# Attention with two softmax axes: block transfers on ScalarE's queue, larger row transfers, keys and queries in ten pieces

### Which function is being tuned?

```python
q = einsum('oc,bchw->bohw', Wq, x) + bq      # 64 channels; k likewise
v = einsum('oc,bchw->bohw', Wv, x) + bv      # 512 channels
e_h = einsum('bchw,bcgw->bhwg', q, k)        # column energies, diagonal masked
e_w = einsum('bchw,bchv->bhwv', q, k)        # row energies
attn = softmax(concatenate([e_h, e_w], -1), -1)
out = gamma * (einsum('bcgw,bhwg->bchw', v, attn[..., :H])
               + einsum('bchv,bhwv->bchw', v, attn[..., H:])) + x
```

### Which lines change?

Four things are changed. For the blocks in the attention passes, ScalarE issues the load of x, the stores of values and the store of keys and queries; the other blocks stay with SyncE. Sums and x move in 12 transfers of eight rows for each channel tile, where there were 24 of four. The kept keys and queries are loaded in ten pieces of 384 KB, one in every second unit of the last column pass, where there was one of 3840 KB. In the passes SyncE issues the load for a later unit, then what is due of stores and loads of the sums.

```diff
+    YR = 2 * R
+    NY = H // YR
+    KQ_PIECES = 10
...
-            def load_kq(b):
-
-                for r in range(NU):
-                    landed(b - 1, CT - 2, r)
-                sp.wait_ge(kq_stored, b * HELD * 16)
-                sp.dma_start(flat(kq_of(b))[:, 0:HELD * BP], keys_queries[b, :, 0:HELD * BP]).then_inc(kq_loaded, 16)
+            def load_kq(b, j):
+
+                if j == 0:
+                    for r in range(NY):
+                        landed(b - 1, CT - 2, r)
+                    sp.wait_ge(kq_stored, b * HELD * 16)
+                some = slice(j * (HELD // KQ_PIECES) * BP, (j + 1) * (HELD // KQ_PIECES) * BP)
+                sp.dma_start(flat(kq_of(b))[:, some], keys_queries[b, :, some]).then_inc(kq_loaded, 16)
...
             def store_y(b, ct, r):
-                sp.wait_ge(att_kept, b * UNITS + ct * 2 * NU + NU + r + 1)
-                sp.dma_start(out[b, ct * P:(ct + 1) * P, r * R:(r + 1) * R, :],
-                             sum_of(b, ct)[:, r * R:(r + 1) * R, :]).then_inc(out_stored[r], 16)
+                sp.wait_ge(att_kept, b * UNITS + ct * 2 * NU + NU + (r + 1) * (YR // R))
+                sp.dma_start(out[b, ct * P:(ct + 1) * P, r * YR:(r + 1) * YR, :],
+                             sum_of(b, ct)[:, r * YR:(r + 1) * YR, :]).then_inc(out_stored[r], 16)
...
                 for k in range(UNITS):
                     ct, u = divmod(k, 2 * NU)
                     rows, u = divmod(u, NU)
-                    began = blocks_before(ct, rows, u) if more else []
-                    for i in began:
-                        load_x(next_n + i + 2)
                     if k + AHEAD < UNITS:
                         load_values(first + k + AHEAD)
-                    if rows and u >= 1:
-                        store_y(b, ct, u - 1)
-                    if not rows and u == 0 and ct:
-                        store_y(b, ct - 1, NU - 1)
-                    if not rows and 0 < ct < CT - 1:
-                        landed(b, ct - 1, u)
-                        load_y(b, ct + 1, u)
-                    if more and not rows and ct == CT - 1 and u == GAP // 2 - 1:
-                        load_kq(b + 1)
-                    for i in began:
-                        store_values(next_n + i)
-                        store_kq(next_n + i)
+                    r, rest = divmod(u, YR // R)
+                    if rest == 0 and rows and r:
+                        store_y(b, ct, r - 1)
+                    if rest == 0 and not rows and ct and r == 0:
+                        store_y(b, ct - 1, NY - 1)
+                    if rest == 1 and not rows and 0 < ct < CT - 1:
+                        landed(b, ct - 1, r)
+                        load_y(b, ct + 1, r)
+                    if rest == 1 and not rows and more and ct == CT - 1 and 0 < r <= KQ_PIECES:
+                        load_kq(b + 1, r - 1)
...
@@ ScalarE, block(n) @@
                 b, i = divmod(n, NB)
+                mine = b and i >= PASS_FIRST
+                if mine:
+                    load_x(act, n + 2)
                 if n + 1 < B * NB:
                     split(n + 1)
                 act.wait_ge(v_mm[0], n + 1)
                 act.wait_ge(v_stored[0], n * 16)
                 nc.scalar.activation(v_out[0][:, :], ps[:, V_BANK, 0:C], ACT.Copy).then_inc(v_kept[0], 1)
+                if mine:
+                    store_values(act, n, 0)
                 act.wait_ge(kq_mm, n + 1)
...
                 nc.scalar.activation(kq, ps[:, KQ_BANK + n % 2, 0:BP],
                                      ACT.Identity, bias=bkq[:, 0:1], scale=1.0).then_inc(kq_kept, 1)
+                if mine:
+                    store_values(act, n, 1)
+                    store_kq(act, n)
```

More of the change, by code:

```diff
@@ L53, in cross_attention @@
     HELD = NB - PER_CT
+    YR = 2 * R
+    NY = H // YR
+    KQ_PIECES = 10
     assert H == W and NB * BP == H * W and UNITS % SLOTS == 0 and PASS_FIRST + PER_CT * CT == NB
-    assert 4 * RW <= 3 * R * P and CT % 2 == 0 and NCH == 12 and NG % 2 == 0
+    assert 4 * RW <= 3 * R * P and CT % 2 == 0 and NCH == 12 and NG % 2 == 0 and HELD % KQ_PIECES == 0
     with ExitStack() as ctx:
@@ L152, in cross_attention @@
         y_loaded = [sem(f"y_loaded{p}") for p in range(2)]
-        out_stored = [sem(f"out_stored{r}") for r in range(NU)]
+        out_stored = [sem(f"out_stored{r}") for r in range(NY)]
         def chunk_of(e, c):
@@ L166, in held, with load_x, store_values, store_kq @@
             return max(b - 1, 0) * HELD + (min(i + 1, HELD) if b else 0)
+        def load_x(eng, n):
+            b, i = divmod(n, NB)
+            if b == B:
+                return
+            if n >= 2:
+                eng.wait_ge(x_hi_done, n - 1)
+                eng.wait_ge(x_lo_done, n - 1)
+            eng.dma_start(x_in[n % 2][:, :, :],
+                         x[b].rearrange("(t p) h w -> p t (h w)", p=P)[:, :, i * BP:(i + 1) * BP]
+                         ).then_inc(x_loaded[n % 2], 16)
+        def store_values(eng, n, t):
+            b, i = divmod(n, NB)
+            eng.wait_ge(v_kept[t], n + 1)
+            eng.dma_start(values[b].rearrange("t n c -> n t c")[i * BP + t * P:i * BP + (t + 1) * P, :, :],
+                          v_out[t][:, :].rearrange("p (t c) -> p t c", t=CT)).then_inc(v_stored[t], 16)
+        def store_kq(eng, n):
+            b, i = divmod(n, NB)
+            if b and i < HELD:
+                eng.wait_ge(kq_kept, n + 1)
+                eng.dma_start(keys_queries[b, :, i * BP:(i + 1) * BP], kq_out[:, :]).then_inc(kq_stored, 16)
         block_ = ctx.enter_context(nc.Block())
@@ L220, in load_y @@
             def load_y(b, ct, r):
-                sp.dma_start(sum_of(b, ct)[:, r * R:(r + 1) * R, :],
-                             x[b, ct * P:(ct + 1) * P, r * R:(r + 1) * R, :]
+                sp.dma_start(sum_of(b, ct)[:, r * YR:(r + 1) * YR, :],
+                             x[b, ct * P:(ct + 1) * P, r * YR:(r + 1) * YR, :]
                              ).then_inc(y_loaded[(b + ct) % 2], 16)
             def store_y(b, ct, r):
-                sp.wait_ge(att_kept, b * UNITS + ct * 2 * NU + NU + r + 1)
-                sp.dma_start(out[b, ct * P:(ct + 1) * P, r * R:(r + 1) * R, :],
-                             sum_of(b, ct)[:, r * R:(r + 1) * R, :]).then_inc(out_stored[r], 16)
+                sp.wait_ge(att_kept, b * UNITS + ct * 2 * NU + NU + (r + 1) * (YR // R))
+                sp.dma_start(out[b, ct * P:(ct + 1) * P, r * YR:(r + 1) * YR, :],
+                             sum_of(b, ct)[:, r * YR:(r + 1) * YR, :]).then_inc(out_stored[r], 16)
             sp.dma_start(wv_raw, wv_t.rearrange("(t p) o -> p t o", p=P)).then_inc(params_in, 16)
@@ L236, in _ @@
             sp.dma_start(diag[:, :], diag_d).then_inc(params_in, 16)
-            load_x(0)
-            load_x(1)
+            load_x(sp, 0)
+            load_x(sp, 1)
             for n in range(NB):
-                load_x(n + 2)
-                store_values(n)
+                load_x(sp, n + 2)
+                for t in range(2):
+                    store_values(sp, n, t)
                 if n == 2:
                     sp.wait_ge(lo_split, 2)
-                    for r in range(NU):
+                    for r in range(NY):
                         load_y(0, 0, r)
@@ L253, in block @@
                     if more:
-                        load_x(next_n + i + 2)
-                        store_values(next_n + i)
-                        store_kq(next_n + i)
+                        load_x(sp, next_n + i + 2)
+                        for t in range(2):
+                            store_values(sp, next_n + i, t)
+                        store_kq(sp, next_n + i)
                 if b:
-                    for r in range(NU):
+                    for r in range(NY):
                         landed(b - 1, CT - 1, r)
@@ L277, in _ @@
                     rows, u = divmod(u, NU)
-                    began = blocks_before(ct, rows, u) if more else []
-                    for i in began:
-                        load_x(next_n + i + 2)
                     if k + AHEAD < UNITS:
                         load_values(first + k + AHEAD)
-                    if rows and u >= 1:
-                        store_y(b, ct, u - 1)
-                    if not rows and u == 0 and ct:
-                        store_y(b, ct - 1, NU - 1)
-                    if not rows and 0 < ct < CT - 1:
-                        landed(b, ct - 1, u)
-                        load_y(b, ct + 1, u)
-                    if more and not rows and ct == CT - 1 and u == GAP // 2 - 1:
-                        load_kq(b + 1)
-                    for i in began:
[L293 to L296, removed]
+                    r, rest = divmod(u, YR // R)
[8 more added lines that the diff above has]
+                        load_kq(b + 1, r - 1)
+                store_y(b, CT - 1, NY - 1)
+            for r in range(NY):
                 landed(B - 1, CT - 1, r)
@@ L334, in energies @@
                 if b:
```

(6 more changed lines are left out.)

### Where does the old version spend its time?

One profiled execution on the slowest core, in us unless ns is written; L12 is line 12 of the kernel. 1 busy time (PEld: TensorE's weight loads), 2 busy tenths in 40 slices (PEclk: granted clock), 3 DMA queues, 4 the chain that ended last, 5 costly groups with the idle time before them and its releaser, 6 DMA issues.

```text
span 4471.2 us, 68493 instructions
## 1 busy us (share of the span) xinstructions
PE 4181.4 (94%) x27296; PEld 3848.1 (86%) x27296; DVE 2137.5 (48%) x3220; ACT 1175.4 (26%) x1827; POOL 500.0 (11%) x300
## 2 busy tenths in 40 slices
PE   8998999999997999989999899998999899995999
PEld 6897988888887898888889798897988888885999
DVE  2246444564446644465445644456444564447333
ACT  2254111531115311162114411154111531116000
POOL 0005000230003200032000500004000220005000
PEclk9999999999998999999999999999999999998555
DMA  6535898648984499855996569954898649972675
GB/s 180 153 87 159 256 276 262 203 136 255 275 270 160 138 280 285 261 167 155 291 307 208 156 210 287 276 188 152 260 277 257 197 134 274 287 252 98 176 230 177
DMA packets 1103894, 967.06 MB, mean 216 GB/s; under 512 B 67040, under 2 KB 1028448, under 8 KB 1102688
## 3 DMA queue, kind: packets, MB, share of 16 engines
q1 hardware_dynamic: 1103584, 962.70, 71.7%
HBM read 632.92 MB, written 329.52 MB: 215 GB/s over the span
## 4 chain that ended last, share of the span: by engine, by line
PE 80%; DMA 9%; DVE 4%; SPq 3%; ACT 2%; issue 1%; POOL 1%; POOLq 0%; ACTq 0%; DVEq 0%
PE ps L317 33%; PE ps L379 29%; PE ps L325 8%; DMA ring<-values 7%; PE ps L348 6%; PE ps L342 3%; SPq L221 2%; DVE e_col L578 1%; DVE e_col L586 1%; DMA x_in<-x_dram 1%; PE ps L369 1%; DMA values<-v_out 1%; DVE x_lo L527 1%; SPq L218 1%; ACT e_row L474 1%
## 5 line engine op out<-in xcount | busy, mean ns | idle before, releaser
L317 PE MATMUL ps<-w_hi,x_hi 128*128 128x512 f32 x2304 | 951.5, 413 | 110.9 <-DVE x_lo L527 110.9
L317 PE MATMUL ps<-w_lo,x_hi 128*128 128x512 f32 x2304 | 925.6, 402 | 0.0
L317 PE MATMUL ps<-w_hi,x_lo 128*128 128x512 f32 x2304 | 924.0, 401 | 0.0
L379 PE MATMUL ps<-e_col,ring 96*128 96x96 f32 x6144 | 817.3, 298 | 58.0 <-DMA ring<-values 56.8
L379 PEld LDWEIGHTS ps<-e_col,ring 96*128 96x128 f32 x6144 | 798.7, 214 | 69.4 <-DMA ring<-values 67.5
L379 PE MATMUL ps<-e_row,ring 96*128 96x96 f32 x6144 | 798.2, 295 | 19.8 <-DMA ring<-values 19.5
L379 PEld LDWEIGHTS ps<-e_row,ring 96*128 96x128 f32 x6144 | 784.2, 211 | 26.5 <-DMA ring<-values 25.7
L598 DVE SCALAR_TENSOR_TENSOR sums<-ps,gamma_bv,sums 128x384 f32<-128x384 f32 x768 | 474.2, 617 | 507.5 <-PE ps L379 507.5
L595 DVE TENSOR_TENSOR sums<-ps,sums 128x384 f32<-128x384 f32 x768 | 428.3, 558 | 477.9 <-PE ps L379 477.9
L535 DVE COPY v_out<-ps 128x512 f32<-128x512 f32 x288 | 198.9, 691 | 932.5 <-PE ps L317 932.5
L317 PEld LDWEIGHTS ps<-w_hi,x_hi 128*128 128x128 f32 x2304 | 453.6, 197 | 199.9 <-issue 112.3
(11 more groups left out here) (52 smaller groups left out, 3434.1 us busy)
## 6 DMA issues: line engine op xcount, KB each, us to landing
ring<-values SPq DMA_DIRECT2D x1536, 192.0 KB, 4.2
x_in<-x_dram SPq DMA_DIRECT2D x288, 512.0 KB, 5.7
values<-v_out SPq DMA_DIRECT2D x576, 256.0 KB, 2.8
sums<-x_dram SPq DMA_DIRECT2D x768, 192.0 KB, 4.7
out_dram<-sums SPq DMA_DIRECT2D x768, 192.0 KB, 4.1
keys_queries<-kq_out SPq DMA_DIRECT2D x210, 128.0 KB, 2.6
sums<-keys_queries SPq DMA_DIRECT2D x7, 3840.0 KB, 12.2
sums<-wv_t_dram SPq DMA_DIRECT2D x1, 1024.0 KB, 5.5
```

The source lines that it names most:

```text
L317: mm = nc.tensor.matmul(ps[:, V_BANK + t, 0:C], v[p][:, k, at], w[:, k, :], start=(i == 0), stop=(i == 3 * KT - 1))
L379: mm = nc.tensor.matmul(ps[:, bank, r * W:(r + 1) * W], ring[0:H, s, r, :], a[:, u * R + r, :], start=True, stop=True)
```

### What were the times without the change?

| | |
|---|---|
| time, median of 3 | 4456.73 us (4450.58 to 4461.44) |
| profiled execution: time / span | 4473.03 us / 4471.2 us |
| mean granted TensorE clock | 0.924 |
| TensorE busy | 4181.4 us (94%) |
| VectorE / ScalarE busy | 2137.5 us (48%) / 1175.4 us (26%) |
| ring load: number, KB each, median us from issue to landing | 1536, 192.0, 4.2 |
| load of kept keys and queries: the same | 7, 3840.0, 12.2 |
| SyncE's queue, stopped at the stores of values (L187) for ScalarE / VectorE | 1002.9 us / 635.2 us |

### What happened to the run time?

New time over old: 1.031, so slower.

The kernel after takes 4590.03 us (median of 4, 4559.98 to 4600.15) against 4454.0 us (median of 4) of the kernel before beside it: ratio 1.031, 95% interval 1.0275 to 1.0344. It is slower by about 136 us, where 4405 us had been forecast. The profiled execution has a span of 4598.2 us against 4471.2 us, and a mean granted clock of 0.914 against 0.924. One of the four runs of the kernel after was granted 0.924, like the profiled run of the kernel before, and still took 4559.98 us against 4473.03 us: the clock is a part of the loss and not the whole.

The account below looks back on a forecast made before the run. TensorE was taken to set the time, waiting in the passes for the ring, 76.3 us in all. Gains of 25 + 23 + 4 = 52 us gave 4405 us, between 4355 and 4465.

Parts of the forecast that it names:

- 25 us for the pieces: Loading keys and queries in ten pieces over a column pass returns most of about 30 us lost around seven single loads.
- 23 us for a SyncE that keeps up: In the passes, block transfers on another queue and half the stores of sums save half of 46 us short waits.
- 4 us for the clock: In the passes' windows the clock of 0.91 to 0.94 gains a little when stalls go; none on the last image.
- the way to the other side: ScalarE issues x in the eight-unit stretch, losing half a microsecond in each of 168: 4516 us; slower by over 0.2%, chance 0.16.

### Why was the prediction wrong?

**The main cause.** The change moved the load of x for a block's second successor from the beginning of the block into the stretch of eight units before it, and there it delays the ring loads that the end of the stretch waits for, above all the eighth unit's. With nothing but this load put into the middle of the block the changed kernel took 4400.07 us, ratio 0.9883 (0.9812 to 0.9954), against 1.031 with the load where the change has it. That is 4.3% of the time, about 190 us, or 1.1 us for each of the 168 blocks. The other way round, the kernel before with nothing but this load put after the stores of the previous block, on SyncE's queue, took 4626.71 us, ratio 1.0386 (1.0325 to 1.0447).

**The mechanism, in this kernel's times.** Each unit reads one of the six slots of a ring that SyncE loads. Eight units in a row take 7.28 us, 0.91 us each, and six of them are in the ring when a stretch begins. Where nothing is late, TensorE starts the seventh 5.33 us and the eighth 6.23 us into the stretch. Their loads can go out only as slots come free, the first 1.06 us into the stretch. The table has medians over the 161 whole stretches of each trace, in us from the start of the stretch; x is 512 KB, a ring load 192 KB. "x in mid-block" and "x early" stand for kernels in which nothing but that load was moved.

| kernel | x issued | seventh unit's load: issued, landed | eighth unit's load: issued, landed | stretches with a wait | ring waits, whole run |
|---|---|---|---|---|---|
| before | 5.9 before the start | 1.08, 4.38 | 2.05, 6.14 | 50 | 76.3 |
| after, x in mid-block | 2.87 before the start | 1.06, 4.08 | 1.95, 5.64 | 44 | 48.5 |
| before, x early on ScalarE's queue | 0.26 | 1.07, 5.35 | 2.08, 6.58 | 80 | 90.8 |
| after | 1.22 | 1.06, 4.36 | 1.95, 7.15 | 136 | 143.8 |
| after, sums by four rows | 1.22 | 1.06, 4.46 | 1.99, 7.40 | 149 | 178.9 |
| before, x early on SyncE's queue | 1.13 | 1.55, 5.78 | 2.63, 6.91 | 120 | 143.2 |

Before the change the seventh unit's load had about 1 us to spare and the eighth's 0.1 us. In the kernel after, ScalarE still has a store of values and one of keys and queries to issue when the units begin, so x goes out between the two ring loads: the seventh unit's load is not touched, and the eighth's lands 0.9 us too late. During a block, 7 us long, the ring needs nothing: that is where SyncE had put x, if only because it went through its program in order and reached the block late. The 512 KB of x are an estimated 1.6 to 2.0 us of transfer, at the 334 and 262 GB/s of two windows of 40 us in the passes before.

**The step that failed.** The prediction added up gains alone, 25 us for the pieces, 23 us for a SyncE that keeps up and 4 us for the clock; its sum has no term for the new moment at which x is loaded. That term measured about 190 us. The prediction named the mechanism, ScalarE issuing x in the stretch where the lead of five units, 4.5 us, "hardly exceeds" the landing time of 4.2 us, but as the way to the other side, with a chance of 0.16. The order of work shows without any trace that x must go there: ScalarE's part of a block begins with the load of x, and between two blocks it has only the last stores to issue first, so the load goes out just after the units start, 0.7 to 1.6 us in the trace. A lead of 4.5 us beside a landing of 4.2 us was a reason to take the late ring load as the likeliest case. The size in that rival was also too small: 0.5 us for each stretch, 84 us, where the runs show 1.1 us.

**The clock.** The part that made it larger was left out of that rival: a wait also costs clock. The mean granted clock fell from 0.924 to 0.914. Time at half clock, 1.2 GHz, is 2 x (1 - mean clock) x span, and half of it is lost: that makes 111 us more at half clock and 56 us lost; the additional idle time at the ring was 67.5 us. The traces tie the two together stretch by stretch. In the block behind a stretch, taken over its first 6.5 us, the clock was full every time where the stretch had no ring wait (111 of 111 stretches before, 25 of 25 after). Behind stretches with 1 us of waits or more it fell in 17 of 21 before and in 54 of 62 after, and behind those with shorter waits in 6 of 29 and 10 of 74.

**The ten pieces: right in size.** 25 us were counted. The pieces alone took 4420.13 us, ratio 0.9943, which is 25 us (9 to 41), and the longest ring wait fell from 7.3 to 2.2 us. The seven waits behind the single load, 36.1 us in all, went away; the short waits grew by 15.0 us, which the prediction did not have.

**A SyncE that keeps up: not borne out.** The prediction put 23 us on the blocks' transfers leaving SyncE's queue and on half the stores, as half of 46 us of short ring waits, and 4 us on the clock. With eight rows and ten pieces, but the blocks' transfers on SyncE, the kernel took 4401.65 us, ratio 0.9894 (0.9824 to 0.9964); that is 22 us below the pieces alone, but the two intervals overlap. Nor do the traces show these 22 us where the prediction put them. With the larger transfers SyncE did keep up: the sixth ring load of a stretch went out at 5.53 us instead of 6.46 us. But it landed at 11.46 us instead of 11.70 us, and the ring waits are 53.6 us against 55.2 us. What parts the two traced executions is the clock, 0.938 against 0.928: by the same reckoning that is 48 us of the 53.5 us between their spans, and over half of it lies in the last image, which has no blocks. With the transfers on ScalarE as well, and x in mid-block, the kernel took 4400.07 us, no measurable difference, although its SyncE stood still at blocks' values for 1057.8 us and the one-queue kernel's for 1785.6 us. The Trainium skill (Trainium Kernel Development and Optimization, Key Constraints) says of transfers from several engines that "issuing from several engines concurrently only saves the sequencer's issue time"; the two ratios, 0.9894 and 0.9883, agree. That the change without the move of x comes out at 4400 us, so near the forecast of 4405 us, is therefore in part luck: one of the three gains is shown.

**The other rivals.** With four rows at once and all else as in the change the kernel took 4636.1 us, ratio 1.044 (1.0363 to 1.0518): the transfers of 384 KB did not make the loss. Nor does it need two queues that share the engines, since on one queue the early load cost 3.9%. The Trainium skill (DMA: Bandwidth & Descriptors, Queues, rings and completion order) says that each DMA engine takes turns between the queues that have work; that is no contradiction, but in this kernel the delay comes as well when x stands ahead in the ring's own queue.

**What stays open.** With the early load as the only change, on ScalarE's queue, the kernel before lost only 1.3% (4517.13 us, ring waits 90.8 us), a third of what it lost on SyncE's, and the change without that load gained 1.2%; yet together they lost 3.1%. The table says where the difference comes from. Alone on ScalarE's queue, x went out 0.26 us into the stretch and both ring loads landed within 0.4 us of their time. On SyncE's queue it also held the issue of the seventh unit's load back by 0.48 us, and 84.1 us of the waits stand before that unit. In the kernel after, the stores ahead of x on ScalarE's queue put it just before the eighth unit's load, and 129.9 us stand before that one. These are readings of the traces: no run moved x by steps, so how the loss depends on the moment is not measured.

### What carries over to other kernels?

A queue that runs in program order fixes when its transfers start, and a stall in it can be worth keeping: before moving a large transfer to an engine with nothing to do, work out when that engine will issue it, and which loads are then in flight without slack. Here the same 512 KB cost nothing that shows during the 7 us of a block, and over 1 us for each stretch of units. Judge a load at its own place and not by the median of all: ring loads landed after 4.2 us in the median against a lead of 4.5 us, but the one that decided, the eighth unit's, had 0.1 us to spare before the change. Price a wait on TensorE with the clock that it takes along: 67.5 us of additional idle time came with 56 us lost to the lower clock.

### What did the runs show that had not been expected?

The last image's passes, with no blocks between the units, run at half clock almost from end to end, before the change and after it, though TensorE shows no idle time. A window of 100 us in them, kernel before:

```profile
4300.00:4400.00 100.00, 100.00 (x471) 100.00 (x470) 34.63 (x59) 0.00 (x0) 0.00 (x0) 0.50 0.72 222
```

In this trace the units begin at 4141.2 us. The clock had been full for 23.9 us, fell 1.4 us after they began and didn't rise again before the end. In the profiled run with eight rows and ten pieces on SyncE's queue the units begin at 4067.7 us, and the clock stayed full for the first 34 us of them before it fell:

```profile
4060.00:4100.00 40.00, 35.96 (x325) 34.75 (x324) 26.88 (x45) 2.59 (x6) 2.39 (x2) 1.00 0.61 185
4100.00:4380.00 280.00, 269.10 (x1264) 268.86 (x1264) 92.93 (x159) 0.00 (x0) 0.00 (x0) 0.51 0.65 206
```

In six of the eight traces the clock fell 1.4 to 2.4 us after these units began, in the other two 34 and 47 us after, and it never rose again. These passes then take about 326 us in the six, and 302 and 296 us in the two. So a stage made of these units alone was not granted the full clock for long, and the moment at which it fell moved the time of these passes by 24 to 31 us, about as much as the gains that the prediction counted. Why it falls there is not shown.
